# Graph kernel: half of the attention output's work between the last steps of the first gather loop, the whole type histogram in the second

**Profiler page.** One profiled execution on the slowest core, in us unless ns is written; L12 is line 12 of the kernel. 1 busy time (PEld: TensorE's weight loads), 2 busy tenths in 40 slices (PEclk: granted clock), 3 DMA queues, 4 the chain that ended last, 5 costly groups with the idle time before them and its releaser, 6 DMA issues.

```text
span 3400.9 us, 30545 instructions
## 1 busy us (share of the span) xinstructions
PE 1405.8 (41%) x4457; PEld 579.3 (17%) x4458; DVE 2071.0 (61%) x3695; ACT 1244.2 (37%) x3287; POOL 1784.0 (52%) x1794
## 2 busy tenths in 40 slices
PE   3124434544524333334623333434233332245995
PEld 2001111111101111001401111111011110033652
DVE  5845656666645455456656667777565665674366
ACT  0013323333322222334344555555444444442222
POOL 3465556655555564665166666665666666513012
PEclk9986666565656566556555555555555555567997
DMA  5322212222222121222011212111111111112640
GB/s 125 77 51 47 48 44 56 52 49 51 49 51 52 45 54 46 53 56 54 23 41 48 49 49 59 49 49 51 47 49 49 39 46 25 24 52 85 219 139 7
DMA packets 133357, 192.17 MB, mean 57 GB/s; under 512 B 71839, under 2 KB 87668, under 8 KB 133136
## 3 DMA queue, kind: packets, MB, share of 16 engines
q0 software_dynamic: 57424, 91.61, 13.1%
q1 hardware_dynamic: 47604, 70.70, 6.6%
q10 hardware_dynamic: 28269, 29.18, 2.4%
HBM read 148.38 MB, written 39.84 MB: 55 GB/s over the span
## 4 chain that ended last, share of the span: by engine, by line
issue 24%; DVE 19%; PE 15%; ACT 15%; DVEq 9%; another core or an unknown queue 8%; ACTq 8%; DMA 1%; POOL 0%; SPq 0%; POOLq 0%
ACT arena L1433 9%; PE mm L934 4%; PE mm L782 2%; DVE red L2107 2%; DVE red L2233 2%; DVE arena L2093 2%; PE hist L1017 2%; PE l L842 2%; PE tp L1017 1%; ACT T L1347 1%; ACT arena L1350 1%; DVE score L2073 1%; ACT arena L1430 1%; DVEq L2106 1%
## 5 line engine op out<-in xcount | busy, mean ns | idle before, releaser
L596 POOL DMA_INDIRECT arena<-kv_tab,rec x815 | 810.4, 994 | 599.6 <-DMA rec<-rec_window 330.4
L596 POOL DMA_INDIRECT arena<-b_tab,lin x815 | 819.0, 1005 | 509.2 <-issue 273.9
L842 PE MATMUL l<-arena,identB 128*128 128x512 bf16 x996 | 404.6, 573 | 482.2 <-issue 215.5
L1433 ACT ACTIVATE arena<-arena,lin 128x64 f32<-128x64 f32 x1984 | 507.6, 335 | 227.6 <-issue 227.3
L934 PE MATMUL mm<-Wshared,eaT 48*128 48x512 f32 x248 | 234.2, 1096 | 715.8 <-ACT eaT L1427 362.3
L2233 DVE TENSOR_REDUCE red<-arena 128x128 f32<-128x2048 f32 x189 | 459.1, 2484 | 15.9 <-issue 14.9
L2093 DVE TENSOR_SCALAR arena<-arena,digit 128x512 bf16<-128x512 int16 x744 | 257.0, 413 | 166.8 <-issue 84.1
L1347 ACT ACTIVATE T<-arena,negcode 128x512 f32<-128x512 int16 x248 | 164.6, 711 | 257.0 <-issue 243.4
L842 PEld LDWEIGHTS l<-arena,identB 128*128 128x128 bf16 x996 | 113.4, 129 | 769.1 <-issue 410.8
L864 PE MATMUL hist<-arena,oh_lo 125*128 125x225 bf16 x400 | 170.7, 584 | 153.8 <-DVE arena L2064 106.9
L934 PEld LDWEIGHTS mm<-Wshared,eaT 48*128 48x128 f32 x248 | 72.1, 320 | 806.8 <-ACT eaT L1427 375.1
(11 more groups left out here) (433 smaller groups left out, 2334.9 us busy)
## 6 DMA issues: line engine op xcount, KB each, us to landing
arena<-at_tab SPq DMA_DIRECT2D x50, 800.0 KB
at_tab<-T ACTq DMA_DIRECT2D x25, 800.0 KB
arena<-kv_tab,rec POOLq DMA_INDIRECT x815
arena<-b_tab,lin POOLq DMA_INDIRECT x815
at_pack<-arena SPq DMA_DIRECT2D x25, 256.0 KB
T<-at_pack SPq DMA_DIRECT2D x25, 256.0 KB
lin_tab<-lin ACTq DMA_DIRECT2D x62, 64.0 KB
lin<-lin_tab SPq DMA_DIRECT2D x62, 56.0 KB
```

What stands on the lines that cost most here:

```text
L596: return pool.indirect_dma_start(dst, None, table, offs(ap=index, axis=0))
L842: last = pe.matmul(l3[:, 0, :], identB[:], hot[:, j], start=False, stop=True, skip_group_check=True)
L1433: last = act.activation(dst[:, s], hh[u][:, s, 0:C], ACT.Identity, bias=bias[:, s:s + 1])
```

**Timings so far.**

| what | value |
|---|---|
| median of 3 runs | 3386.73 us (3382.2 to 3389.12) |
| the profiled execution, its span | 3402.82 us, 3400.9 us |
| busy: TensorE, VectorE, ScalarE, GpSimd | 1405.8, 2071.0, 1244.2, 1784.0 us |
| GpSimd's 815 row gathers of the first loop: busy, idle before them | 810.4 us, 599.6 us, of it 330.4 us ended by the record copy |
| GpSimd's 815 row gathers of the second loop: busy, idle before them | 819.0 us, 509.2 us |
| ScalarE's 1984 masked copies (128x64) of the second loop | 507.6 us |
| VectorE's 189 reductions of the second loop | 459.1 us |
| TensorE's 8 histogram matmuls of a step | 0.58 us each |

**Reference program.**

```python
# layer 0: attention along the edges (4 heads of 16)
score = exp(clip(sum(k[src] * q[dst], -1) / 8, -5, 5))
wv = segment_sum(v[src] * score, dst) / (segment_sum(score, dst) + 1)
h = x @ Wf + bf + wv @ Wo + bo
x = layernorm(x + h + (layernorm(h) * gamma + beta))
# layer 1: h = edge terms of (m[dst], m[src], attributes) through Wpre
s1, s2 = segment_sum(h, dst), segment_sum(h * h, dst)
mn, mx = segment_min(h, dst), segment_max(h, dst)
# ... mean, min, max, std -> Wpost -> gated update -> x = layernorm(x + .)
# layer 3: for each node the number of edges of each of 9 relations, as source and as target
```

**Modification.** The first loop runs to four pairs before its end; the last eight steps are written out, and the first half's work (12 blocks) is put between them: the division of the sums after the first, its products with Wo after the first and third, the sums' addition and the normalisations after the following ones. The second normalisation of that half ends after the loop, and the second half follows there as before. The record copies and their window bookkeeping go from ScalarE to SyncE, which starts a copy once the step's operands are written (lin_ready); the stores of the adjacency counts stay on SyncE and go into the same loop. The histogram leaves the first loop; the second takes two parts of it in each of its first 50 steps. The squares and the masked copies of the second loop are written with the slots innermost (C, SLOTS), so that ScalarE writes at a stride of 64 bytes and VectorE reduces three of the four tiles along contiguous elements. Some tiles move to other addresses.

```diff
@@ -138,9 +138,10 @@
         accS = at(17300, P, NB, 2 * C)
         accS1, accS2 = accS[:, :, 0:C], accS[:, :, C:]
 
-        hh = [at(4160 + 4240 * u, P, SLOTS, 2 * C) for u in range(2)]
-        hmax = [at(6352 + 4240 * u, P, SLOTS, C) for u in range(2)]
-        hmin = [at(7376 + 4240 * u, P, SLOTS, C) for u in range(2)]
+        hh = [at(4160 + 4240 * u, P, SLOTS, C) for u in range(2)]
+        hsq = [at(5184 + 4240 * u, P, C, SLOTS) for u in range(2)]
+        hmax = [at(6352 + 4240 * u, P, C, SLOTS) for u in range(2)]
+        hmin = [at(7376 + 4240 * u, P, C, SLOTS) for u in range(2)]
         aR = at(20500, P, NB, C)
         mpR = at(22100, P, NB, C)
         sR = at(23700, P, NB, C)
...
@@ -374,6 +374,10 @@
         NW = 40
         TP_H1 = 8 * len(GROUPS) + 1
         HALVES = [GROUPS[0:3], GROUPS[3:]]
+        FRONT = HALVES[0][-1][-1] + 1
+        TAIL = 4
+        front_pairs = lambda engine: engine.value_load(totI[0:1, 3:4], min_val=HI + 1 - TAIL, max_val=STEPS // 2 - 8)
+        sum_cols = lambda b: slice((b - FRONT) % NB * P, ((b - FRONT) % NB + 1) * P)
         W1T = T2[0:C, 1100:1100 + C]
 
         B_PARTS = [list(range(0, 8)), list(range(8, 12)), list(range(12, 20)), list(range(20, NB))]
...
@@ -506,9 +510,46 @@
             dma(infoR[:].bitcast(F32), own_rows[:, :, 3 * C:]).then_inc(info_in, 16)
             dma(ownR, own_rows[:, :, 0:3 * C]).then_inc(own_in, 16)
 
-            for b in range(NB):
-                sp.wait_ge(at_ready, b + 2)
-                dma(at_pack[b], atS).then_inc(at_out, 16)
+            offset = sp.alloc_register("window_offset")
+            asked_for = sp.alloc_register("windows_asked")
+
+            def step_word(g):
+                return sp.value_load(stepW[0:1, bass.ds(g, 1)], min_val=0, max_val=WMAX)
+
+            def to_step(g):
+
+                left, fresh = step_word(g - 1) & 31, step_word(g) & 64
+                sp.reg_add(offset, offset, left)
+                sp.reg_mul(offset, offset, sp.snap(1 - (fresh >> 6)))
+                sp.reg_add(asked_for, asked_for, sp.snap(fresh >> 2))
+
+            def copy_records(u):
+                at_ = nc.s_assert_within(sp.snap(offset), 0, WSLOTS - SLOTS)
+                source = wide[:, bass.ds(at_, SLOTS), :]
+                sp.wait_ge(LOOP0.win_landed, sp.snap(asked_for))
+                dma(rec[u][:], source).then_inc(LOOP0.rec_ready[u], 16)
+
+            sp.wait_ge(steps_in, 16)
+            sp.reg_mov(offset, 0)
+            sp.reg_mov(asked_for, 16)
+            copy_records(0)
+            to_step(1)
+            copy_records(1)
+            pairs = sp.value_load(totI[0:1, 0:1], min_val=HI + 1, max_val=STEPS // 2 - 8)
+            with aligned(sp, 0, pairs) as i:
+                for u in range(2):
+                    to_step(2 * i + u + 2)
+                    sp.wait_ge(lin_ready, 2 * i + u + 1)
+                    copy_records(u)
+                    word = step_word(2 * i + u)
+                    new = word & 32
+                    with sp.If(new > 0):
+                        done = finished(word)
+                        sp.wait_ge(at_ready, done + 1)
+                        dma(at_pack[bass.ds(done - 1, 1)].rearrange("a p n -> (a p) n"), atS).then_inc(at_out, 16)
+            sp.wait_ge(at_ready, NB + 1)
+            dma(at_pack[NB - 1], atS).then_inc(at_out, 16)
+
             def lin_rows(i, u):
                 return lin_tab[u][bass.ds(i, 1)].rearrange("a p n -> (a p) n")
 
@@ -681,12 +722,10 @@
             gather_loop(LOOP0, G, kv_tab)
             pool.wait_ge(bias_clear, 1)
             pool.wait_ge(a_copied, NB)
-            pool.memset(T1[C:C + 1], 1.0).then_inc(ones_back, 1)
-            for k, half in enumerate(HALVES):
-                w = slice(half[0][0], half[-1][-1] + 1)
-                pool.wait_ge(h_summed, k + 1)
-                pool.tensor_tensor(ownR[:, w, 2 * C:], ownR[:, w, 2 * C:], ownR[:, w, C:2 * C], ALU.add).then_inc(
-                    feats_added, 1)
+            pool.memset(T1[C:C + 1, 0:P * (NB - FRONT)], 1.0).then_inc(ones_back, 1)
+            pool.wait_ge(h_summed, 1)
+            pool.tensor_tensor(ownR[:, FRONT:, 2 * C:], ownR[:, FRONT:, 2 * C:], ownR[:, FRONT:, C:2 * C],
+                               ALU.add).then_inc(feats_added, 1)
             pool.wait_ge(b_out, 16 * len(B_PARTS))
             pairs = pool.value_load(totI[0:1, 0:1], min_val=HI + 1, max_val=STEPS // 2 - 8)
             listed = [pool.alloc_register(f"rows_listed{u}") for u in range(2)]
...
@@ -881,33 +920,48 @@
...
+
+            def attended(g, copied):
+                pe.wait_ge(tp_evac, copied)
+                product_group([(P, (C * j, C * (j + 1)), [(T1[0:C + 1, sum_cols(b)], Wo[:])])
+                               for j, b in enumerate(g)])
+
+            def transpose_front(g):
+                k = ring["tp"]
+                pe.wait_ge(tp_evac, k)
+                for j, b in enumerate(g):
+                    last = pe.transpose(tp[0:C, 1, j * P:(j + 1) * P], sR[:, b], ident[:])
+                last.then_inc(tp_full, 1)
+                ring["tp"] = k + 1
+
+            front = front_pairs(pe)
+            with aligned(pe, 0, front) as i:
                 for u in range(2):
-                    step0(i, u, True)
-            with aligned(pe, HI, pairs) as i:
-                for u in range(2):
-                    step0(i, u, False)
+                    step0(i, u)
+            for t in range(2 * TAIL):
+                step0(front + t // 2, t % 2)
+                if t == 0:
+                    pe.wait_ge(sums_done, WV)
+                    for g in HALVES[0]:
+                        transpose_front(g)
+                    attended(GROUPS[0], ring["tp"])
+                    attended(GROUPS[1], ring["tp"])
+                if t == 2:
+                    attended(GROUPS[2], ring["tp"])
             pe.wait_ge(ohA_ready, 2 * pairs + 1)
             count_slots(onehotA).then_inc(ohA_summed, 1)
             transpose_counts(NB)
             pe.wait_ge(at_ready, NB + 1)
 
-            pe.wait_ge(sums_done, WV)
-            def attended(g, copied):
-                pe.wait_ge(tp_evac, copied)
-                product_group([(P, (C * j, C * (j + 1)), [(T1[0:C + 1, cols(b)], Wo[:])])
-                               for j, b in enumerate(g)])
-
-            for gi, g in enumerate(GROUPS):
+            pe.wait_ge(sums_done, WV + 1)
+            pe.wait_ge(tp_evac, ring["tp"])
+            for gi, g in enumerate(HALVES[1]):
                 transpose_group([sR[:, b] for b in g])
                 if gi == 1:
                     pe.wait_ge(ones_back, 1)
                 if gi:
-                    attended(GROUPS[gi - 1], ring["tp"] - 1)
-            attended(GROUPS[-1], ring["tp"])
+                    attended(HALVES[1][gi - 1], ring["tp"] - 1)
+            attended(HALVES[1][-1], ring["tp"])
 
             pe.wait_ge(mm_evac, ring["mm"])
             a_and_root = Wabm[:].rearrange("k (t c) -> k t c", c=C)[:, 0:3:2]
@@ -935,7 +989,8 @@
                                      start=True, stop=True)
                 last.then_inc(edge_terms, 1)
                 if with_hist:
-                    count_types(1, 2 * i + u + 2 * HI, u)
+                    for j in range(2):
+                        count_types(2 * (2 * i + u) + j, j)
 
             pe.wait_ge(mm_evac, ring["mm"])
             pe.wait_ge(w_diag, 1)
...
+            def copy_sums_of(g, bank):
+
+                k = ring["tp"]
+                lo = sum_cols(g[0]).start
+                act.wait_ge(tp_full, k + 1)
+                act.activation(T1[0:C, lo:lo + P * len(g)], tp[0:C, bank, 0:P * len(g)], ACT.Copy).then_inc(tp_evac, 1)
+                ring["tp"] = k + 1
+
+            def step0(i, u):
...
-                        if j == 0:
-                            act.drain()
-                            to_step(2 * i + u + 2)
-                            copy_records(u)
-                    last.then_inc(ohA_ready, 1)
-                    with act.If(new > 0):
-                        copy_tiles(finished(word))
+                    step0(i, u)
+            for t in range(2 * TAIL):
+                step0(front + t // 2, t % 2)
+                if t == 0:
+                    for g in HALVES[0]:
+                        copy_sums_of(g, 1)
+                if t == 5:
+                    std(*first)
             act.wait_ge(ohA_summed, 2 * pairs + 1)
             copy_counts(NB)
             copy_tiles(NB)
-            copy_all(T1, C)
-
-            def std(lo=0, hi=NB):
-
-                asked()
-                act.activation(S(STD_)[:, lo:hi], S(VAR_)[:, lo:hi], ACT.Sqrt, bias=epsb[:], scale=1.0 / C).then_inc(
-                    act_r, 1)
+            for gi, g in enumerate(HALVES[1]):
+                copy_sums_of(g, ring["tp"] % 2)
+                if gi == 1:
+                    std(*first)
 
             MM_A = 2 + len(PAIRS) + len(GROUPS)
 
@@ -1392,9 +1445,6 @@
                 for g in half:
```

(94 more changed lines are left out.)

**Effect.** New time over old: 0.9592, so faster.

| | before | after |
|---|---|---|
| median | 3395.02 us (10 runs) | 3255.29 us (9 runs, 3243.62 to 3266.55) |
| ratio, 95% interval | | 0.9592 [0.9572, 0.9612] |
| profiled execution's span | 3400.9 us | 3250.8 us |

A forecast was written before the change was run, and what follows sets the result against it. Two gather loops of 62 steps each were taken to set the time. First loop -90, work between loops -18 + 8, second loop's matmuls +20: -80 us, giving 3307 us, range 3235 to 3395.

The forecast's parts named there:

- What bounds the first loop: First gather loop: GpSimd's wait before regathering a buffer, ended by VectorE or the record copy, lies on the path.
- Its size: First gather loop: earlier record copies and removed histogram compares together save 3 us over 31 pairs, about 90 us.
- the record copies: First loop: started by SyncE after the operands, they let the buffer's release end GpSimd's wait, about 1.2 us less per pair.
- the histogram's two compares: First loop: two VectorE compares ahead of the buffer's release, 0.69 + 1.09 = 1.78 us, leave the loop.
- The work between the last eight steps: Between the loops: some 18 us of first-half work vanishes behind the last eight steps, against 8 us charged.
- The second loop: VectorE even, 1.78 us more histogram against 1.96 us shorter reductions per step; TensorE's added matmuls cost perhaps 20 us.
- TensorE's added matmuls: Second loop: eight more matmuls in 50 steps, costing time where they end a step, perhaps 20 us.
- The strongest way to the other side: Second loop: ScalarE's strided writes add 1.96 us in 62 steps, 120 us, giving 3427 us; chance of slower 0.18.

**Why the prediction was right in direction and range, and short by 60 us.**

The prediction was 3307 us, 80 us below the 3387 us measured till then; the kernel took 3255.29 us, 140 us below the 3395.02 us of the kernel before run beside it. The main cause of the outcome is the first gather loop: the two changes in it, record copies (the copies that GpSimd's gathers read their addresses from) started earlier by SyncE and the histogram moved out, make up 128 of the 140 us. With both undone, and the rest of the change kept, the kernel took 3383.38 us, and its first loop 1421.7 us for 1421.3 us before the change and 1292.3 us after.

- **What bounds the first loop: right.** The prediction had GpSimd's wait on the path, ended by the record copy, with VectorE's release next in line. Before, the copy ended 330.4 us of GpSimd's idle time ahead of row gathers; after, it ends 7.8 us, and the release ends 204.6 us:

```profile
L637 POOL DMA_INDIRECT arena<-kv_tab,rec x815 | 791.7, 971 | 466.4 <-issue 253.1 <-DVEq L2153 204.6 <-DMA rec<-rec_window 7.8
```

- **Its size: too small, and here lies the term that was mis-sized: the record copies.** The sum took one wait per pair of steps and shortened it by 1.2 us for the records (37 us in 31 pairs) and by 1.78 us for the histogram's two compares (55 us), about 90 us. (The 1.2 us came from a single wait, 792.3 - 791.0, which is 1.3.) The copies moved to SyncE alone, in the kernel before, shortened the first loop by 70.0 us, not 37. With them moved, the histogram put back alone lengthened it by 51.7 us, near its 55 us. Together that is 121.7 us, for 129.0 us in all. The count of one wait per pair was right: over steps 6 to 51 of the trace before, GpSimd stood idle 11.7 us on average ahead of the first gather of an even step and 0.8 us ahead of that of an odd one, and the record copy ended an idle time of over 0.4 us in 21 of the 23 even steps and one of the 23 odd ones. What failed is that the sum let the copies cost only their delay behind the release. In even steps the median time from VectorE's last read of a buffer to the next gather into it fell from 2.3 to 1.1 us with the whole change, just the 1.2 us forecast, and to 0.8 us with the copies alone moved: 1.5 us, 47 us in 31 pairs, of the 70.0 us measured. What the other 23 us are isn't shown. In the changed kernel the delay is enough: with the copies alone put back the median is 3.4 us, 2.3 us more, 71 us in 31 pairs, and the first loop was 60.1 us longer.

- **The work between the last eight steps: right.** Forecast 18 us saved behind the loop and 8 us lost in it. With the same work placed behind the loop the kernel took 3269.09 us, 14 us more; the loop was then 9.9 us shorter, and the stretch behind it 20.7 us longer. So the work put between the last steps is worth about a tenth of the gain, as far as 14 us can be told from a spread of 22 us among the runs of each kernel.

- **The second loop: wrong.** The prediction had VectorE even (two histogram parts, 1.78 us more per step, against reductions 1.96 us shorter) and TensorE's added matmuls ending some steps, 20 us longer in all; the loop got 3.3 us shorter. TensorE's histogram products do hold more of the chain of work that ended last (followed back by the profile from the last instruction), 4.9% of the loop's first 50 steps for 3.1% before (53 for 34 us), but taking one part out of each step again (histogram back in both loops) made the loop 9.7 us longer, not shorter. And VectorE's gain was worth nothing: with squares and copies laid out as before its reductions took 461.5 us for 340.9 us, and the second loop was 47.0 us shorter (1239.3 for 1286.3 us) and the whole kernel 37 us faster, at 3218.65 us. What mostly sets the step after the change is ScalarE's square and copies (34.7% of that chain), then TensorE's products of the edge attributes (10.4%) and one addition of VectorE. The timeline after shows one such round:

```profile
1883.71 1.98 ACT L1480 ACTIVATE arena<-arena 128x1024 f32<-128x1024 f32 x1 [5.12 <-DVE arena L2343]
1885.48 7.77 ACT L1483 ACTIVATE arena<-arena,lin 128x64 f32<-128x64 f32 x32
...
1897.03 0.27 ACT L1477 ACTIVATE eaT<-tp 48x128 f32<-48x128 f32 x1 [0.61 <-issue]
1902.42 1.95 ACT L1480 ACTIVATE arena<-arena 128x1024 f32<-128x1024 f32 x1 [5.12 <-issue]
```

  Here ScalarE stands still for little but the 5.12 us in which TensorE multiplies (3.78 us) and VectorE adds (1.22 us).

- **The strongest way to the other side came true at half its size.** It said that ScalarE's strided writes could pay what VectorE's strided reads pay, 1.96 us per step, 120 us in all. The square pays 0.91 us (1967 - 1057 ns); the 32 copies pay little, 7.77 us for 7.74 us in a step that nothing else disturbs. 62 x 0.91 = 56 us stand against the 47.0 us measured in the second loop. The Trainium skill's page "SBUF — State Buffer", section "Door 1: The DMA port swizzle", says that an access that crosses to a new 16-byte line pays a penalty. The square's 1967 ns at a stride of 64 bytes for 1057 ns, and VectorE's 1953 ns at a stride for 1207 ns, agree; the copies hardly show it.

- **What stays open.** Why the layout costs 47.0 us with two histogram parts per step and 6 to 11 us with one, though the square pays the same 0.91 us in both; and why the second loop with the old layout and two parts (1239.3 us) is 50 us shorter than the loop before with one (1289.6 us). Part of it is seen in ScalarE's copies: the 32 of an odd step, from the start of the first to the end of the last, averaged over 25 pairs, span 15.7 us before, 13.5 us after, and 8.8 us with the old layout and two parts; those of an even step 8.1, 8.2 and 10.6 us. The excess over 7.8 us is the slow issue described at the end. With the old layout and two parts VectorE's reductions, too, are on the path: they hold 18.8% of the chain that ended last over the first 50 steps, for ScalarE's copies 10.4%. What places the slow issue wasn't tried.

**What to carry to other kernels.**

Price a late transfer by moving its start alone, not only by how late it lands: the copies' delay behind the release was 1.2 us per pair, 37 us, and starting them elsewhere saved 70.0 us. Two changes that shorten the same wait are worth undoing together as well as singly: here 129.4 us for 60.1 and 51.7 us. An engine with little else to do can issue the transfers that another engine starts in the middle of its work. Before moving a stride from a reader to a writer, see which of the two engines sets the step: here VectorE was relieved of 120 us, ScalarE's squares took 56 us more, and the loop got 47.0 us longer.

**What the runs showed of the hardware that was not expected.**

For part of most pairs of steps, in all these kernels, engines issue slowly: one instruction about every 1.4 us. ScalarE after the change, odd step of the second loop:

```profile
1909.79 0.41 ACT L1483 ACTIVATE arena<-arena,lin 128x64 f32<-128x64 f32 x1 [0.99 <-issue]
1911.19 0.40 ACT L1483 ACTIVATE arena<-arena,lin 128x64 f32<-128x64 f32 x1 [1.00 <-issue]
1912.60 0.40 ACT L1483 ACTIVATE arena<-arena,lin 128x64 f32<-128x64 f32 x1 [1.00 <-issue]
```

Undisturbed, 32 of these take 7.77 us, 0.24 us each. In the first loop the sequencers of VectorE, ScalarE and GpSimd, which run the register and branch instructions, mostly slow down in the same stretches of 10 to 30 us. Of their instructions 283, 329 and 259 that wait for nothing take 0.66 to 0.74 us there before; after, 261, 3 and 251, and 351 on SyncE, which then issues the record copies: 871 and 866 in all. The Trainium skill's page "Runtime: NRT & Kernel Launch", section "Instruction fetch mechanics", says that a taken branch out of the fetched window costs a fetch by DMA. That is no full account here: the instruction queues moved 23 and 37 packets in the whole span before, 23 and 43 after, and between the score reductions of steps 4 and 50 of the first loop only 2 before and none after, while almost every pair of steps there has its slow stretch. What slows the issue is not known from these runs.
